# Attention in tiles of 128 queries by 4 heads, with fp32 transposes, half of the mask added by GpSimd, and K and V loaded from SyncE

### What is the reference?

```python
# B, S, D = 2, 2048, 512; N_HEAD = 16; HEAD_DIM = 32; all fp32
q = (x @ Wq + bq).reshape(B, S, N_HEAD, HEAD_DIM).transpose(0, 2, 1, 3)
k, v = ...                                             # likewise
scores = jnp.einsum('bhqd,bhkd->bhqk', q / math.sqrt(HEAD_DIM), k)
scores = scores + attention_bias                       # [2, 16, 2048, 2048] fp32
scores = jnp.where(src_mask, -jnp.inf, scores)         # [2, 1, 2048, 2048] bool
probs = jax.nn.softmax(scores, axis=-1)
ctx = jnp.einsum('bhqk,bhkd->bhqd', probs, v)
ctx = ctx.transpose(0, 2, 1, 3).reshape(B, S, D)
```

### Which lines change?

A tile is now 128 queries by 4 heads, and two tiles alternate. Scores of a unit go into two PSUM tiles of 1024 keys, which VectorE adds and reduces in two instructions instead of four. Probabilities are turned as whole fp32 words, 16 transposes per unit, four to a bank, in 3 banks; VectorE copies one bank in four, ScalarE three. The mask is stored already multiplied by -1e30; for heads 1 and 3 GpSimd adds it to the bias in SBUF before VectorE needs it, for heads 0 and 2 TensorE adds it by an identity matmul. The product with V takes 128 queries at a time. K and V are loaded by SyncE, in pieces as the last use of the old ones ends, and GpSimd's weight splitting is spread over the tiles.

```diff
-                        nc.scalar.copy(mask_bf[n][:], mask_in[n][:].bitcast(U8)).then_inc(m_cast, 1)
+                        nc.scalar.activation(mask_bf[n][:], mask_in[n][:].bitcast(U8), ACT.Copy, scale=MASKED).then_inc(m_cast, 1)
...
-    RING = 7
-    SHARED = ((0, 0), (2, 0), (4, 1), (6, 1))
     LEAD = 2
...
+    HALF = S // 2
+    QN = 4
+    QK = KT // QN
+    TURNS = 3
+    PV_AT = (0, KT // 2, 0, KT // 2)
+    BY_DVE = (0,)
+    BY_POOL = (1, 3)
...
-        probs_t = [sb(f"probs_t{c}", [P, HG, KH, QB]) for c in range(2)]
+        probs_t = [sb(f"probs_t{n}", [P, HG, KT, P]) for n in range(2)]
...
-        ring = [k.ps(ctx, f"ring{n}", [P, 512]) for n in range(RING)]
+        score = [k.ps(ctx, f"score{c}", [P, HALF]) for c in range(2)]
+        turn_ps = [k.ps(ctx, f"turn_ps{n}", [P, 512]) for n in range(TURNS)]
...
+                def refill(g, t, first, last):
+                    n, s, it = t % 2, g * NQ + t, g * (NQ // 2) + t // 2
+                    ahead = not (last and t >= NQ - 2)
+                    for h in range(HG):
+                        sp.wait_ge(turned, (number(it, n, h) + 1) * QN)
+                        sp.sem_inc(sp_idle, 1)
+                        if ahead:
+                            load_bias(sp, s + 2, n, h)
+                        if h < 2 and t == NQ - 1 and not last:
+                            load_k(sp, g + 1, h + LEAD)
+                        if h >= LEAD and t == NQ - 2 and not last:
+                            load_k(sp, g + 1, h - LEAD)
+                        if h == 0 and ahead:
+                            sp.wait_ge(sc_ready, (number(it, n, HG - 1) + 1) * 2)
+                            sp.sem_inc(sp_idle, 1)
+                            sp.wait_ge(premasked, (s + 1) * len(BY_POOL))
+                            sp.sem_inc(sp_idle, 1)
+                            load_qm(sp, s + 2, n)
+                        if h == 1 and not (first and t < 2):
+                            store_ctx(sp, s - 2, n)
+                        if h % 2 and t == 0 and not first:
+                            load_v(sp, g, h // 2)
...
+                def premask(g, t, h):
+
+                    n = t % 2
+                    it = g * (NQ // 2) + t // 2
+                    pool.wait_ge(bias_loaded[n * HG + h], it * 16 + 16)
+                    pool.wait_ge(qm_loaded[n], it * 80 + 80)
+                    pool.sem_inc(pool_idle, 1)
+                    at = unit[n * HG + h][:]
+                    nc.gpsimd.tensor_tensor(at, at, mask[n][:], ALU.add).then_inc(premasked, 1)
+
+                def tiles(g, last=False):
+                    for t in range(NQ):
+                        premask(g, t, BY_POOL[0])
+                        if t < WORK:
+                            split_rows(g, t)
...
+                        premask(g, t, BY_POOL[1])
...
+                def scores(it, n, h, c):
+
+                    if c == 0:
+                        pe.wait_ge(qm_loaded[n], it * 80 + 80)
+                        pe.wait_ge(k_loaded[h], group(it) * 64 + 64)
+                    wait(pe, summed[c], number(it, n, h))
+                    for part in range(2):
+                        cols = slice(c * HALF + part * 512, c * HALF + (part + 1) * 512)
+                        at = score[c][:, part * 512:(part + 1) * 512]
+                        last = mm(at, qst[n][:, h, :], kst[h][:, cols], start=True, stop=h in BY_POOL)
+                        if h not in BY_POOL:
+                            last = mm(at, keep.eye_bf[:], mask[n][:, cols], start=False, stop=True)
+                    last.then_inc(sc_ready, 1)
+
+                def turn(it, n, h, r):
+
+                    if r == 0:
+                        pe.wait_ge(exp_done, number(it, n, h) + 1)
+                    bank = turn_bank(n, h, r)
+                    wait(pe, turn_free[bank], freed_before(it, n, h, r))
+                    for j in range(QK):
+                        keys = slice((r * QK + j) * P, (r * QK + j + 1) * P)
+                        last = nc.tensor.transpose(turn_ps[bank][:, j * P:(j + 1) * P], unit[n * HG + h][:, keys], keep.eye[:])
+                    last.then_inc(turned, 1)
...
+                        for h in range(HG):
+                            last = mm(ctx_ps[h * DH:(h + 1) * DH, :], vt[:, kt, h * DH:(h + 1) * DH], probs_t[n][:, h, kt, :],
+                                      start=(kt == 0), stop=(kt == KT - 1))
...
+                def slot(it, n, h, first, last):
+                    ahead = (it, n, h + LEAD) if h + LEAD < HG else after(it, n) + (h + LEAD - HG,)
+                    more = not (last and n == 1 and h + LEAD >= HG)
+                    if more:
+                        scores(*ahead, 0)
+                    turn(it, n, h, 0)
+                    turn(it, n, h, 1)
+                    if more:
+                        scores(*ahead, 1)
+                    turn(it, n, h, 2)
+                    if not (first and n == 0):
+                        begin = sum(PV_AT[:h])
+                        weigh(*before(it, n), range(begin, begin + PV_AT[h]))
+                    turn(it, n, h, 3)
...
+            def take(eng, copy, it, n, h, r):
+
+                bank = turn_bank(n, h, r)
+                eng.wait_ge(turned, number(it, n, h) * QN + r + 1)
+                wait(eng, pv_done, it * 2 * QN + n * QN - 2 * QN + r + 1)
+                copy(probs_t[n][:, h, r * QK:(r + 1) * QK, :], turn_ps[bank][:].rearrange("p (j q) -> p j q", q=P)).then_inc(turn_free[bank], 1)
...
+                def add_bias(it, n, h, c):
+
+                    u = n * HG + h
+                    if c == 0 and h in BY_POOL:
+                        dve.wait_ge(premasked, (it * 2 + n) * len(BY_POOL) + BY_POOL.index(h) + 1)
+                    elif c == 0:
+                        dve.wait_ge(bias_loaded[u], it * 16 + 16)
+                    dve.wait_ge(sc_ready, number(it, n, h) * 2 + c + 1)
+                    dve.sem_inc(idle, 1)
+                    cols = slice(c * HALF, (c + 1) * HALF)
+                    nc.vector.tensor_tensor_reduce(out=unit[u][:, cols], in0=score[c][:], in1=unit[u][:, cols], scale=1.0, scalar=LOWEST,
+                                                   op0=ALU.add, op1=ALU.max, accum_out=part_max[:, u, c:c + 1]).then_inc(summed[c], 1)
```

More of the change, by code:

```diff
@@ L815, in attend @@
[L815 to L825, removed]
@@ L851, in load_bias @@
[L851 to L859, removed]
+        v_loaded = [k.sem(f"at_v_loaded{n}") for n in range(2)]
@@ new lines, in attend, with freed_before @@
+        idle, pool_idle, sp_idle = (k.sem("at_" + n) for n in ("idle", "pool_idle", "sp_idle"))
+        w_loaded, w_high, w_low, w_stored, e_loaded = (k.sem("at_" + n) for n in ("w_loaded", "w_high", "w_low", "w_stored", "e_loaded"))
+        PER = UNITS * QN
+        turn_bank = lambda n, h, r: ((n * HG + h) * QN + r) % TURNS
+        fills = [sum(m % TURNS == bank for m in range(PER)) for bank in range(TURNS)]
+        def freed_before(it, n, h, r):
+            m = (n * HG + h) * QN + r
+            return it * fills[m % TURNS] + m // TURNS
@@ L863, in _ @@
             def _(sp):
[L864 to L902, removed]
+                for n in range(2):
+                    load_qm(sp, n, n)
+                    for h in range(HG):
+                        if n == 0:
+                            load_k(sp, 0, h)
+                        load_bias(sp, n, n, h)
+                    if n == 0:
+                        for half in range(2):
+                            load_v(sp, 0, half)
@@ new lines, in _ @@
+                for t in range(NQ):
+                    refill(0, t, True, False)
+                with sp.Fori(1, B * NHG - 1) as g:
+                    for t in range(NQ):
+                        refill(g, t, False, False)
+                for t in range(NQ):
+                    refill(B * NHG - 1, t, False, True)
+                for s in range(TILES - 2, TILES):
+                    store_ctx(sp, s, s % 2)
+                for n in range(2):
+                    sp.wait_ge(ctx_stored[n], 16 * (TILES // 2))
@@ L1067, in _ @@
+                pool.sem_inc(w_low, 1)
+                load_rows(0, 0)
+                tiles(0)
+                with pool.Fori(1, B * NHG - 1) as g:
+                    tiles(g)
+                tiles(B * NHG - 1, last=True)
+                pool.wait_ge(w_stored, B * NHG * WORK * 32)
             @block.tensor
             def _(pe):
-                pe.wait_ge(masked_set, 1)
-                def all_scores(s, u):
-                    for c in range(NCH):
-                        scores(s, u, c)
@@ new lines, in turn_back @@
+                def turn_back(it, n):
+                    pe.wait_ge(ctx_taken, it * 2 + n + 1)
+                    nc.tensor.transpose(back_ps, ctx_t[:], keep.eye[:]).then_inc(back_ready, 1)
+                def slot(it, n, h, first, last):
[12 more added lines that the diff above has]
+                    turn(it, n, h, 3)
```

(73 more changed lines are left out.)

376 lines of the change are left out of this document (115 added, 261 removed).

### What did one profiled run look like?

The page is one execution under the profiler, slowest core; times in us unless marked ns, Lnnn a source line. Parts: engine busy times, 40 slices in busy tenths (PEclk is TensorE's granted clock), DMA queues, the critical chain, the costliest instruction groups (busy, mean ns, idle before and its releaser), DMA issues. The chain is left out here.

```text
span 5273.5 us, 110095 instructions
## 1 busy us (share of the span) xinstructions
PE 4790.9 (91%) x37436; PEld 3276.6 (62%) x37754; DVE 3310.0 (63%) x7316; ACT 3052.1 (58%) x3068; POOL 783.9 (15%) x896
## 2 busy tenths in 40 slices
PE   4688979999999999999999999977999997999997
PEld 1356855555555555555555555556777786777776
DVE  5463348888888888888888888855344343333333
ACT  4231139999999999999999999953111111111111
POOL 1040012022021120110201202112000001112211
PEclk9688989999999999999999999998999998999999
DMA  6355577787777887878778777767101005004100
GB/s 230 102 188 207 219 237 292 252 298 286 262 286 256 283 289 261 295 274 277 292 258 299 293 259 293 261 215 257 52 25 40 33 25 184 27 26 159 40 24 24
DMA packets 349760, 1038.66 MB, mean 197 GB/s; under 512 B 46180, under 2 KB 128100, under 8 KB 280038
## 3 DMA queue, kind: packets, MB, share of 16 engines
q1 hardware_dynamic: 303254, 863.33, 45.5%
q0 software_dynamic: 46416, 174.10, 10.4%
HBM read 859.03 MB, written 178.26 MB: 197 GB/s over the span
## 5 line engine op out<-in xcount | busy, mean ns | idle before, releaser
L995 ACT COPY probs_t<-ring 128x1024 uint16<-128x1024 uint16 x1280 | 1562.4, 1345 | 0.0
L1045 DVE CUSTOM_DVE_ANT_0 unit<-ring,unit 128x512 f32<-128x512 f32 x2048 | 1318.0, 686 | 374.1 <-remote 207.4
L984 PE MATMUL ring<-eye_bf,unit 128*128 128x128 bf16 x16384 | 1089.3, 219 | 119.8 <-ACT unit L1062 44.6
L1062 ACT ACTIVATE unit<-unit,neg_max 128x2048 f32<-128x2048 f32 x512 | 1035.3, 2022 | 176.9 <-DVE neg_max L1054 174.1
L984 PEld LDWEIGHTS ring<-eye_bf,unit 128*128 128x128 bf16 x16384 | 955.8, 98 | 280.6 <-ACT probs_t L995 133.2
L995 DVE COPY probs_t<-ring 128x1024 uint16<-128x1024 uint16 x768 | 983.5, 1312 | 84.7 <-PE ring L984 84.7
L972 PE MATMUL ring<-k_stack,q_stack 128*128 128x512 f32 x2048 | 977.4, 544 | 30.0 <-DMA mask<-mask_dram 16.9
L973 PE MATMUL ring<-mask,masked 128*128 128x512 bf16 x1730 | 677.5, 392 | 0.0
L1023 PE MATMUL out_ps<-probs_t,v_tile 128*32 128x256 f32 x8192 | 573.2, 386 | 0.0
L972 PEld LDWEIGHTS ring<-k_stack,q_stack 128*128 128x128 f32 x2048 | 401.1, 196 | 266.4 <-issue 256.1
L973 PEld LDWEIGHTS ring<-mask,masked 128*128 128x128 bf16 x2048 | 196.7, 96 | 434.8 <-issue 428.3
(11 more groups left out here) (220 smaller groups left out, 4221.7 us busy)
## 6 DMA issues: line engine op xcount, KB each, us to landing
unit<-in_bias SPq DMA_DIRECT2D x512, 1024.0 KB, 10.0
mask<-mask_dram SPq DMA_DIRECT2D x128, 512.0 KB, 8.1
q_stack<-q_dram SPq DMA_DIRECT2D x512, 64.0 KB, 7.5
k_stack<-k_dram POOLq DMA_DIRECT2D x128, 256.0 KB, 6.6
mask_dram<-mask_bf SPq DMA_DIRECT2D x32, 512.0 KB, 3.5
x2t<-x2t_dram SPq DMA_DIRECT2D x16, 1024.0 KB, 7.7
q_dram<-qk_parts SPq DMA_DIRECT2D x32, 512.0 KB, 2.8
k_dram<-qk_parts SPq DMA_DIRECT2D x32, 512.0 KB, 2.7
```

Source lines behind the costliest of these rows:

```text
L984: last = nc.tensor.transpose(at[:, j * P:(j + 1) * P], src[:, keys, which], keep.eye_bf[:])
L995: copy(dst, ring[n][:].bitcast(U16).rearrange("p (k q) -> p k q", q=P)).then_inc(bank_free[n], 1)
L1045: nc.vector.tensor_tensor_reduce(out=unit[u][:, cols], in0=ring[n][:], in1=unit[u][:, cols], scale=1.0, scalar=LOWEST, op0=ALU.add, op1=AL ...
L1062: nc.scalar.activation(unit[u][:], unit[u][:], ACT.Exp, bias=neg_max[:, u:u + 1], accum_out=total[:, u:u + 1]).then_inc(exp_done, 1)
```

### What were the times without the change?

| | us |
|---|---|
| median of three runs | 5284.04 |
| span of the profiled execution | 5273.5 |
| TensorE busy | 4790.9 (91%) |
| VectorE busy | 3310.0 (63%) |
| ScalarE busy | 3052.1 (58%) |
| GpSimd busy | 783.9 (15%) |

### What was predicted before the run?

The prediction took TensorE and ScalarE together to bound the attention; 512 head tiles at 4.6 us instead of 5.39 make 2355 us instead of about 2760, a gain of about 410 from 5284: 4870 us, range 4730 to 5030.

### Faster or slower?

Run time went down by 6.0%.

The changed kernel takes 4962.32 us (median of four runs, 4950.25 to 4978.23) against 5284.08 us: a ratio of 0.9404, with a 95% interval of 0.938 to 0.9428. That is 322 us less where 414 were predicted, and inside the predicted range.

The account below looks back on a forecast made before the run.

Parts of the forecast that it names:

- ScalarE's copies: ScalarE, per head tile: three copies of half as many elements, about 0.67 us each; ScalarE's time 4.2 us instead of 5.0.
- TensorE's share: TensorE, per head tile: scores with masks, transposes and value product sum to 3.8 to 4.3 us.
- Sixteen fp32 transposes: TensorE: they replace 32 of bf16, each further one about 0.12 us, sixteen 1.9 us, near the 2.0 before.
- The value product: TensorE: instructions double at half the columns, 16 at no more than 0.06 us, 0.5 to 1.0 us.
- the mask matmuls: TensorE: four score and mask pairs take 1.84 us; without the mask in half of the heads, 1.4 us on average.
- GpSimd's add: GpSimd's mask add in two of four heads: four times 1282 ns, 5.1 us; with weight splitting 14 of 18 us.
- the way to a slower kernel: GpSimd's add takes 10 us instead of 5.1: 24 us for four heads, kernel about 5590 us; chance of slower 0.09.
- The next limit: DMA engines during the attention: 0.78 of 5.39 us is 4.2 us per head tile at full share.
- joint pace of 4.6 us: Attention: three resources near 4.2 us, tied by three transpose banks and two score buffers, run at about 4.6 us.
- the sum: Whole attention: 512 head tiles x 4.6 = 2355 us instead of about 2760, a gain of about 410 us.
- a few us at most: Outside the attention: nothing changes by more than a few us.

### Why was the prediction right, and where it was off?

**The forecast of a faster kernel held, and ScalarE's copies are the largest part of the gain.** It was said that ScalarE, which with TensorE bounded the attention, would be relieved most, because three copies of whole fp32 words replace 2.5 copies of twice as many 16-bit words. Measured: 583 instead of 1345 ns a copy (0.67 us was forecast), and ScalarE busy 389 of 500 us instead of 469. With the two bf16 planes put back alone, ScalarE was busy 495 of 500 us and the kernel took 5445.5 us, 483 more than the changed one and 161 more than the one before. So in this kernel the fp32 words carry the gain. That run kept ScalarE at three copies per head tile; whether the rest of the change would lose time with the older 2.5, no run shows.

**TensorE's share was sized well.** Sixteen fp32 transposes were put at 1.9 us from one pair in the trace; eight in a row take 1.04 us, 0.11 each, 1.7 for sixteen. The value product came out at the upper end of what was said, 1 us. The forecast took the mask matmuls off TensorE for half of the heads, and this relief was needed too: with the whole mask on TensorE the kernel took 5132.7 us, 170 more.

**GpSimd's add was bounded safely.** It was put at 5.1 us as four short adds, with 10 us as the way to a slower kernel. It took 4.1 us beside VectorE at two thirds busy. Of a tile's 18 us GpSimd was said to need 14; inside a head group it was busy 11.2, and it waits for bias 39% of the time.

**The next limit was named wrongly.** DMA was called the next limit, 4.2 us at full share for each head tile (128 queries by one head), with a joint pace of 4.6 us. While the same four heads are worked on, that is, inside a head group, the pace was 4.49 us at a DMA share of 0.89, and with half the bias left unloaded the share fell to 0.68 while the pace stayed. TensorE's stream sets it: without its mask matmuls a tile of four head tiles took 17.03 us instead of 17.98, with twice as many 19.19. It does so with waits of its own, since 1.84 us of work made only 0.95 to 1.2 us of time.

**What the sum lacked was the change of head group.** The prediction took one pace for all 512 head tiles. Seven times, K of four heads is replaced, and TensorE has about one tile's time (18 us) between the last use of a head's old K and the first of the new. In that stretch the DMA engines are at full share, K moves slowly, TensorE waits (113 us for K in all), and after a wait its granted clock is at half for a while (0.81 over a stretch of 18 us). That costs 15 to 27 us each time, 144 in all; with K loaded once and kept the kernel took 4824.2 us, 138 less. Had the sum had this term, and 4.49 instead of 4.6 us, it would have come to 511 x 4.49 + 144 + 19 for the start, 2457 us, and the attention took 2459.7 where 2355 was forecast. Part of the closeness is luck: the joint pace of 4.6 us, put 0.11 too high, hid some 56 us of the missing term. DMA was thus a limit where it was not looked for: not in the average, but in a burst.

**The size.** A gain of about 410 us was forecast and 322 came. The profiled executions differ by 309.5 us: 285 from the attention, and some 25 from its earlier start and the shorter part behind it, which the prediction had put at a few us at most.

**What is left in a change of head group** is in parts. K on ScalarE's queue instead of SyncE's is worth 58 us at best (4904.2 us), half of the bias left unloaded 69 us; with three heads' mask on GpSimd and K on ScalarE's queue, K in halves with a semaphore each another 16. With K in halves TensorE waits only 18.6 us for K, but 37.8 us for copies that ScalarE makes late because it issues K in front of them.

**Why K moves slowly** is settled in part. With K on a queue of its own its packets of 8 KB took 540 ns, those of the other queue 462 while K was in flight and 345 otherwise; in the kernel before, on GpSimd's queue and with almost nothing beside K, they took 602 ns, and at full DMA share K moved 221 GB/s where the stretch behind it moved 391. So the bias beside K is not the reason that its packets are slow. When two engines instead of sixteen carried the same rows, into 64 partitions at a time, a packet took 344 ns, so rows 16 KB apart in memory do not by themselves make a packet slow. Whether K is slow with sixteen engines because its pieces reach only 32 partitions, or because of the distance of its rows, no run separates.

### What carries over to other kernels?

Count what a burst must move between the last use of a buffer and its next, not only the average share of the DMA engines: a kernel at a DMA share of 0.78 on average had room, and still lost 144 us at seven reloads once it was changed and ran faster. Moving whole words through PSUM instead of two halves pays on the engines that copy (583 instead of 1345 ns on ScalarE), even where TensorE gains little. Put operands that are replaced rarely on another queue than the stream that never ends, issued by an engine that is free at that moment (ScalarE's queue was worth 58 us, GpSimd's, behind its mask adds, nothing), in pieces that can be used as they land. Do not let a load's slowest dimension shrink: with 32 rows sixteen engines carried it, with 2 planes two, and the kernel took 636 us longer.

### What was not expected of the hardware?

- A fp32 transpose of 128 x 128 costs 0.11 us in a row (eight in 1.04 us) and a bf16 one 0.06 (sixteen in 1.06 us in the kernel before): turning whole words takes no longer than turning both halves.
- A load from a source of [2, 32, 2048] ran on two DMA engines (two closing packets per load instead of 16) and a single issue held the queue for 9.6 to 15.5 us at one change.
- The same 8 KB packet took 540 ns for K and 345 for other loads (462 while K was in flight), and 602 for K with almost nothing beside it in the kernel before; the loads differ in the partitions they reach and in the distance of their rows.
- At K's loads the DMA engines showed full share at 277 GB/s, and with K loaded once 388 GB/s at the same share: share alone does not say what is moved.
